# Maxima of the second attention, one per step of the mixture stage, with the transposition of a half in the eighth step

## What was changed

The eight maxima of a half are spread over eight steps instead of six, one in each; the halves begin eight steps apart instead of seven. The negmax job stands eight steps behind the first max of its half, in the step with the first max of the next half and behind that max (before: seven steps behind, ahead of the first two maxima of the next half, which stand in that same step). The last negmax moves from step b1 + 42 to step b1 + 46.

```diff
     for j in range(2):
         for c in range(KC):
-            at = b1 + 14 + 14 * j + 7 * c
-            spread(side, maxima(1, j, c), at, at + 6)
-            side.setdefault(at + 7, []).append(("negmax", 1, j, c))
+            at = b1 + 14 + 16 * j + 8 * c
+            spread(side, maxima(1, j, c), at, at + 8)
+    for j in range(2):
+        for c in range(KC):
+            side.setdefault(b1 + 22 + 16 * j + 8 * c, []).append(("negmax", 1, j, c))
     side.setdefault(b1 + 43, []).extend(norm(ATT1, 2))
     side.setdefault(b1 + 45, []).append(("scale", ATT1, 2))
     side.setdefault(b1 + 47, []).append(("turn", ATT1, 2))
```

## The program it belongs to

```python
x = x + jnp.tanh(g_ffn[0]) * _L0_ffn_ref(_layernorm(x), ...)      # routed: 3 of 8 zones per batch element
for e in range(N_ZONES):
    z = jax.nn.gelu(x @ Wa[e]) @ Wb[e]                            # 256 -> 1024 -> 256
    zone_outputs = zone_outputs + z * w[:, e, None, None]
...
x = x + jnp.tanh(g_xattn[1]) * _L1_xattn_ref(_layernorm(x), ctx_1024, ctx_1024, ...)
q = _split_heads(Q @ Wq + bq, B)                                  # 16 heads of 16
k = _split_heads(K @ Wq + bq, B)
scores = jnp.einsum('bhqd,bhkd->bhqk', q, k) / jnp.sqrt(D_K)
attn = jax.nn.softmax(scores, axis=-1)
```

## Where the time went without the edit

| what | value |
|---|---|
| time, median of 3 runs | 670.17 us (669.87 to 670.48) |
| span of the profiled execution | 668.4 us |
| TensorE matmul busy | 605.9 us (91%) |
| VectorE busy | 384.4 us (58%) |
| ScalarE busy | 356.3 us (53%) |
| chain that ended last: TensorE / VectorE / ScalarE | 74% / 10% / 5% |
| TensorE busy in 340 to 360, 360 to 380, 380 to 400, 400 to 420, 420 to 440, 440 to 460 us | 20.00, 19.75, 19.46, 18.62, 19.46, 20.00 us |
| its granted clock there | 1.00 |

### Its profile

One profiled execution on the slowest core, in us unless ns is written; L12 is line 12 of the kernel. 1 busy time (PEld: TensorE's weight loads), 2 busy tenths in 40 slices (PEclk: granted clock), 3 DMA queues, 4 the chain that ended last, 5 costly groups with the idle time before them and its releaser, 6 DMA issues.

```text
span 668.4 us, 11546 instructions
## 1 busy us (share of the span) xinstructions
PE 605.9 (91%) x4313; PEld 501.9 (75%) x4313; DVE 384.4 (58%) x813; ACT 356.3 (53%) x615; POOL 147.9 (22%) x218
## 2 busy tenths in 40 slices
PE   2688888897899999999999999999778998999998
PEld 2565565554499899999989888899656776878887
DVE  6668676877753524435545534534586663656654
ACT  4335766676765746546557435535775433443421
POOL 9615355444630000000000000000564210210000
PEclk9879989999999999999999999999989998999999
DMA  7302120212030030300313340020132100000000
GB/s 231 103 27 74 46 55 3 54 47 98 32 126 0 4 124 1 111 17 0 126 25 73 78 145 1 2 96 2 48 96 63 36 2 1 33 1 18 16 33 32
DMA packets 23127, 34.76 MB, mean 52 GB/s; under 512 B 4704, under 2 KB 14048, under 8 KB 23072
## 3 DMA queue, kind: packets, MB, share of 16 engines
q1 hardware_dynamic: 20800, 30.51, 14.8%
q0 software_dynamic: 1984, 3.44, 2.2%
q10 hardware_dynamic: 288, 0.07, 0.0%
HBM read 18.93 MB, written 2.10 MB: 31 GB/s over the span
## 4 chain that ended last, share of the span: by engine, by line
PE 74%; DVE 10%; ACT 5%; issue 3%; POOL 3%; DMA 0%; ACTq 0%; DVEq 0%; POOLq 0%
PE PV L1261 21%; PE SC L1294 21%; PE SC L1261 9%; PE PV L1285 5%; PE AUX L1261 4%; PE SC L1408 3%; PE AUX L1375 3%; DVE NM L1136 3%; PE PV L1294 2%; PE AUX L1294 2%; DVE O L1144 2%; ACT PB L908 2%; ACT XN L853 1%; PE AUX L1333 1%; PE PV L1375 1%
## 5 line engine op out<-in xcount | busy, mean ns | idle before, releaser
L994 DVE TENSOR_TENSOR HL<-HF,HH 128x512 fp32r<-128x512 f32 x96 | 67.2, 700 | 153.5 <-ACT HH L950 153.4
L908 ACT ACTIVATE PB<-SC 77x1024 f32<-77x1024 f32 x96 | 95.4, 1015 | 54.6 <-PE SC L1408 54.3
L1294 PE MATMUL SC<-WBH,HL 128*128 128x256 f32 x384 | 108.7, 283 | 0.0
L1294 PE MATMUL SC<-WBH,HH 128*128 128x256 f32 x384 | 108.6, 283 | 0.0
L1294 PE MATMUL SC<-WBL,HH 128*128 128x256 f32 x384 | 108.6, 283 | 0.0
L950 ACT ACTIVATE HH<-PV 128x512 fp32r<-128x512 f32 x96 | 57.3, 597 | 72.1 <-PE SC L1294 72.1
L945 ACT ACTIVATE HF<-PV 128x512 f32<-128x512 f32 x96 | 57.2, 596 | 54.8 <-PE PV L1261 52.8
L718 POOL TENSOR_TENSOR RSTD<-RSTD,NHALF 128x4 f32<-128x4 f32 x16 | 17.8, 1115 | 290.8 <-DVE RSTD L1068 290.8
L1261 PE MATMUL PV<-XH,WAH 128*128 128x512 f32 x192 | 77.6, 404 | 1.0 <-DVE O L1144 1.0
L1294 PEld LDWEIGHTS SC<-WBL,HH 128*128 128x128 f32 x384 | 72.8, 189 | 3.9
L1294 PEld LDWEIGHTS SC<-WBH,HH 128*128 128x128 f32 x384 | 72.5, 189 | 4.0 <-DVE HL L994 0.3
(11 more groups left out here) (252 smaller groups left out, 1216.0 us busy)
## 6 DMA issues: line engine op xcount, KB each, us to landing
QG<-QH SPq DMA_DIRECT2D x96, 64.0 KB, 2.0
WSA<-in_wa SPq DMA_DIRECT2D x6, 1024.0 KB, 5.0
WSB<-in_wb SPq DMA_DIRECT2D x12, 512.0 KB, 6.4
QG<-QL SPq DMA_DIRECT2D x48, 64.0 KB, 2.0
X<-in_x SPq DMA_DIRECT2D x4, 512.0 KB, 6.3
QG<-QH POOLq DMA_DIRECT2D x32, 64.0 KB, 2.3
out_x<-X SPq DMA_DIRECT2D x8, 256.0 KB, 2.3
QG<-QL POOLq DMA_DIRECT2D x16, 64.0 KB, 2.3
```

The costliest lines, as they stand in the source:

```text
L908: act.activation(probs(n)[0:S, :, :], scores(n)[0:S, :, :], ACT.Exp, scale=SCALE[a]).then_inc(exp_done, 1)
L994: return dve.tensor_tensor(dst, raw, hi.bitcast(F32), ALU.subtract)
L1294: ins = pe.matmul(ps[:, D * (t % 2):D * (t % 2 + 1)], lhs[:, block], rhs, start=first and t == 2 * i and n == 0, stop=last and t == 2 * i ...
```

## Forecast, written ahead of the run

TensorE was taken to set the pace in the mixture's second half; removing three waits for NMT saves 2.5 us at a cost of about 0, so 670.2 - 2.5 = 667.7 us, range 666.8 to 669.2.

## Measured

The kernel needs nearly the same time, 0.44% less.

| | before | after |
|---|---|---|
| time, median (lowest to highest) of 22 runs each | 669.73 us (668.49 to 673.10) | 667.06 us (664.74 to 670.41) |
| ratio to before, 95% interval | | 0.9956 (0.9943 to 0.9969) |
| span of the profiled execution | 668.4 us | 666.6 us |
| TensorE matmul busy | 605.9 us | 606.1 us |
| from the transposition of tile 1 to that of tile 2 | 111.02 us | 107.79 us |

What follows compares the result with a forecast made beforehand.

Steps and rivals of the forecast that it cites:

- TensorE sets the pace, so that what is taken there comes off the time: Second half of the mixture stage: TensorE's waits from 355 to 475 us total only 2.7 us, so savings there shorten the time.
- a milder way to lose half the gain: The attention behind the mixture stage gives half of the 2.5 us back, for 669 us; no separate chance stated.
- all three waits would go: Three waits of a max matmul for ScalarE's copy NMT vanish, the turn's bank being next wanted a step or more later.
- the removal is worth 2.5 us: Three NMT waits make 2.5 of TensorE's 2.7 us of waits, the longest 1.4 us; removing them saves 2.5 us.
- the turn would not have to wait for VectorE's reduction of the last max of its half, one step ahead: Reduction ends at 404.82 us, the turn one step on comes at 405.1 us or later, leaving 0.3 us.
- The strongest way to the other side: VectorE's late reductions at four turns and the third tile's normalisation cost 5 us against 2.5 gained: 672.5 us; slower given 0.04.
- The level of the time: Whole kernel: 670.2 us before, minus 2.5 us, gives 667.7 us after the change.

## Looking back

### Why the prediction was right about the cause and short on its size

**The main cause.** The gain is the removal of three waits of TensorE for a PSUM bank. During the second half of the mixture the small jobs share two banks: a max (TensorE computes scores into a bank, VectorE reduces them to row maxima NM) and a turn (TensorE transposes the maxima of a half into a bank, ScalarE copies them out to NMT). Before, in three places one step held a turn and two maxima: the second max wanted the bank that the turn had just filled, and ScalarE emptied it only behind work of its own for the step. TensorE, which sets the pace there, stood still. Such a place is called a collision here. Without the collisions the stretch from the transposition of tile 1 to that of tile 2 is 107.79 us and not 111.02 us, 3.23 us less, and the kernel takes 667.06 us and not 669.73 us (ratio 0.9956, interval 0.9943 to 0.9969). Moving only the turn, by one step, into a step without a max gave the same stretch, 107.88 us, and a ratio of 0.9958 (0.9934 to 0.9983); the new spacing with the collisions kept gave 111.01 us and a ratio of 1.0014 (1.0000 to 1.0028). The even spread of the maxima is thus one way to keep a second max out of the turn's step, and has no merit of its own here.

**That TensorE sets the pace, so that what is taken there comes off the time: right.** After the change its list of waits from 355 to 473.3 us holds 0.2 us in all, and in the two profiled executions the part behind the stretch is as long as before (200.2 and 200.3 us). Nothing was given back in the attention that follows, which had been named as a milder way to lose half the gain. The Trainium skill (Perfetto Trace Analysis, Matmuls) advises that independent matmul groups rotate through different PSUM banks, so that the emptying of one overlaps the next group's matmuls. This case's traces agree, and show that two banks are enough here where no step wants three fillings: the same copy, finished 1.8 us after the turn's start before and 1.6 us after it in the changed kernel, held TensorE up for 1.38 us before and not at all after.

**That all three waits would go: right.** No wait for the copy NMT is left in the stretch. The turn's bank, forecast to be wanted back a step or more later, is wanted back two steps later: the turn starts at 414.66 us, and the maxima behind it at 417.60 (the other bank) and 420.65 us.

**That the removal is worth 2.5 us: too small, and the step that failed.** The sum took the idle time in the list of waits as the whole cost of the waits. The lengths of the steps say more. From the turn to the first max of the next step, the three steps took 4.15, 4.99 and 4.15 us before, and 3.15, 3.14 and 3.15 us in a kernel with one max per step and the turn ahead of it. The second max alone adds 0.23 us. So the three stops cost 0.77 + 1.62 + 0.77 = 3.2 us for idle times of 0.54 + 1.38 + 0.54 = 2.5 us, some 0.24 us more each. The total time could not show this, since the interval of its gain, 2.1 to 3.8 us, holds 2.5 as well as 3.2; the stretch does.

The rows show where the 0.24 us lie. In an unbroken flow a matmul begins before the end recorded for the one before it: four matmuls of two maxima (441.61, 0.57 us long) end at 442.18 by the row, while the product behind them starts at 442.02.

```profile
441.61 0.57 PE L1375 MATMUL AUX<-KA,QG 96*128 96x154 f32 x4
...
442.02 0.43 PE L1261 MATMUL PV<-XH,WAH 128*128 128x512 f32 x1
```

Idle time is counted from such an end, so at a stop the lost overlap of 0.16 us is not in it. The restart is slow as well: behind the stop the second max takes 0.29 us up to the next product, and not 0.23 us.

```profile
409.05 0.50 ACT L936 ACTIVATE WBH<-WSB,WK 128x256 fp32r<-128x256 f32 x1
...
409.88 0.45 PE L1375 MATMUL AUX<-KA,QG 96*128 96x154 f32 x2 [1.38 <-ACT NMT L893]
410.17 0.44 PE L1261 MATMUL PV<-XH,WAH 128*128 128x512 f32 x1
```

0.16 + 0.06 = 0.22 us is nearly all of the 0.24 us. The first of these rows also tells why this stop is longer than the other two: ScalarE has weights to convert in that step, ahead of its copy. The Trainium skill (TensorE: Matmul & The Clock Gate, Single matmul latency) gives about 175 ns for the drain of the array after a single bf16 matmul. The lost overlap of 0.16 us is of that order; that it is the drain is not shown by a run.

**That the turn would not have to wait for VectorE's reduction of the last max of its half, one step ahead: right, with more room than forecast.** At the tightest turn, in a step in which VectorE also splits weights, 0.3 us was expected between the end of the reduction and the turn, and 0.60 us was measured; the turn stands behind a max in its step, which gives 0.2 us of it. The strongest way to the other side, turns that wait about 1 us each and a late normalisation of the third tile, did not occur: the normalisation's factor was there 1.1 us before ScalarE took it up. (5 us lost against 2.5 gained would have been 672.7 us from the starting point of 670.2, not the 672.5 us given for it.)

**The level of the time.** 667.7 us was taken from a median of 670.17 us over three runs that lay within 0.6 us. Over 22 runs the same kernel has a median of 669.73 us and spreads over 4.6 us. 669.73 - 3.2 = 666.5 us would have been the forecast with both numbers right; 667.06 us was measured, and the interval of the ratio holds both. The starting point, 0.4 us too high, and the missing 0.7 us worked in the same direction; that the forecast still lies only 0.6 us above the measured median is in part luck, as that median is 0.5 us above what the stretch makes one expect, within the spread of the runs.

### What to carry to other kernels

Where small jobs share a few PSUM banks inside the steps of a larger loop, count the fillings per step, and which of them are emptied late: a job whose bank is emptied by an engine that has the step's main work ahead of it should be the last that wants that bank until the next step. Price a stop of TensorE by the length of the step with and without it, not by the idle time beside the wait: here the idle time was 2.5 us of a cost of 3.2 us. And for effects of a few us compare a stretch between two fixed instructions in both traces: its length repeated within 0.1 us in kernels whose times spread over several us.

### What the runs showed of the hardware

The stretch between two fixed transpositions was 111.02 and 111.01 us in the two kernels with the collisions and 107.79, 107.88 and 107.86 us in the three without, while the time of one and the same kernel spread over 4.6 us. That spread lies elsewhere, and over the 22 runs of the changed kernel the time goes with the mean granted clock of TensorE: the two runs at 0.982 took 664.82 and 665.63 us, those at 0.967 and 0.964 took 670.24 and 670.41 us. The traces show two places where executions of the same instructions differ.

The first lies ahead of the mixture. For 100 to 180 us (the number behind the last busy time is the granted clock), before and then with the new spacing and the collisions:

```profile
100.00:180.00 80.00, 67.44 (x547) 41.21 (x548) 60.34 (x139) 55.13 (x85) 40.81 (x66) 0.96 0.16 44
```

```profile
100.00:180.00 80.00, 66.25 (x552) 40.83 (x553) 61.58 (x140) 55.88 (x87) 41.97 (x67) 1.00 0.17 49
```

With a mean clock of 0.96 there the mixture's first product starts at 178.74 us, with 1.00 at 177.49 us; up to 100 us the mean was 0.91 in both.

The second lies behind the stretch, in the attention. Each of the two kernels has some 3 us there at the lower clock level (granted 0.50, 1.2 GHz), but not in the same place:

```profile
488.00:492.00 4.00, 3.10 (x36) 2.56 (x37) 3.02 (x6) 2.17 (x3) 2.71 (x4) 0.57 0.84 241
```

```profile
481.50:485.50 4.00, 4.00 (x43) 2.88 (x42) 2.64 (x1) 4.00 (x7) 3.29 (x3) 0.57 0.34 106
```

Before, as in the changed kernel, it falls on matmuls that nothing hides: from the product at 488.90 us to the first max of the third tile at 491.79 us they take 2.89 us, and 1.57 us in the other kernel, at the full clock (487.60 to 489.17 us). With the new spacing and the collisions it comes some 5 us earlier in the course of the work, where TensorE stands idle for 1.08 us in the kernel before, and costs nothing: the way from the transpositions (483.02 and 481.73 us) to the products just named is 5.88 and 5.87 us. The clock falls at a wait of TensorE of 1.20 us in the one and just behind a wait of 2.61 us in the other; the kernel before has that wait of 2.61 us too, and its clock did not fall behind it.

These two places explain why the profiled execution of the kernel with the collisions has a shorter span (665.7 us) than that of the changed kernel (666.6 us), while its median is 4 us longer (671.03 and 667.06 us). It reached the stretch 2.80 us earlier, was 3.22 us longer in it, and 1.3 us shorter behind it (198.9 and 200.2 us). The profiled execution of the changed kernel began its mixture late, at 180.30 us: its clock was 0.90 up to 100 us and 0.96 behind, and its first matmul came 1 us later (13.6 and 12.6 us), since ScalarE had waited 5.63 and not 4.53 us for a weight to arrive. What makes the clock and the arrival differ from one execution to the next was not looked into.
